# An edge network that copies its projected source rows from a table in SBUF instead of loading windows from HBM

## The edit

`tab_b` is loaded once into SBUF as a table with one block of 128 columns for each bucket, on 112 partitions. It takes the place of `xs` and the first part of `hs`; so `xs` is stored to HBM (`parked_d`) group by group in the record stage, and comes back in the node stage. In the edge stage VectorE copies each tile's block from the table to the slot that TensorE reads, three quads ahead, with four slots in place of eight. SyncE loads records for two quads at a time and no windows. The list of buckets now holds places in units of 16 columns, from which both column numbers are computed.

```diff
-        xs = sb("xs", [P, NP])
-        hs = sb("hs", [P, NP])
+        xh = sb("xh", [P, 2 * NP])
+        xs, hs = xh[:, 0:NP], xh[:, NP:2 * NP]
...
-                link(v.tensor_scalar(base_i, base_f, float(BW), None, ALU.mult))
+                link(v.tensor_scalar(base_i, base_f, float(NB - 1), float(UNIT), ALU.min, ALU.mult))
...
                     sp.dma_start(in_group(part_d, q), shared[q % 2]).then_inc(more_in[2 + q % 2].sem, 16)
+                    sp.wait_ge(z2_ready.sem, z2_ready.after(q + 1))
+                    sp.dma_start(in_group(parked_d, q), in_group(xs, q)).then_inc(parked.sem, 16)
...
-        a_win = [hs[:, at[0] + s * RQ * P:at[0] + (s + 1) * RQ * P] for s in range(LR)]
+        PAIR = 2 * RQ
+        blocks = xh[0:BW, 0:NB * P]
+        at[0] = NB * P - NP
+        comb_pair = [in_hs(PAIR * CW) for _ in range(LR // 2)]
+        AR = 4
+        a_all = in_hs(AR * RQ * P)
+        a_win = [a_all[:, s * RQ * P:(s + 1) * RQ * P] for s in range(AR)]
...
+            @block.scalar
+            def _(act):
+                act.dma_start(blocks.rearrange("p (b f) -> p b f", f=P), tab_b.rearrange("(b p) f -> p b f", p=BW))\
+                    .then_inc(table_in.sem, 16)
...
             @block.sync
             def _(sp):
-                def bring(n, s):
-                    first = at_base(n, mybir.EngineType.SP)
-                    sp.wait_ge(pe_z.sem, pe_z.after(n + 1 - LR))
-                    sp.dma_start(in_comb(s)[:, :, BW:], rec_d[bass.ds(n * (RQ * P), RQ * P), :]
-                                 .rearrange("(u e) w -> e u w", e=P)).then_inc(rec_in[s].sem, 16)
-                    for u in range(RQ):
-                        sp.dma_start(tile_of(a_win[s], u)[0:BW, :], tab_b[bass.ds(first[u], BW), :]).then_inc(win_in[s].sem, 16)
+                def bring(m, a):
+                    sp.wait_ge(pe_z.sem, pe_z.after(2 * m + 2 - LR))
+                    sp.dma_start(comb_pair[a].rearrange("e (u w) -> e u w", w=CW)[:, :, BW:],
+                                 rec_d[bass.ds(m * (PAIR * P), PAIR * P), :].rearrange("(u e) w -> e u w", e=P))\
+                        .then_inc(rec_in[a].sem, 16)
...
             @block.vector
...
-                        first = at_base(n - FAR, mybir.EngineType.DVE)
+                        place = places(n - FAR, mybir.EngineType.DVE)
                         v.wait_ge(pe_s.sem, pe_s.after(n - FAR + 1))
                         for u in range(RQ):
-                            cols = F[:, bass.ds(first[u], BW)]
+                            cols = F[:, bass.ds(place[u] * (BW // UNIT), BW)]
...
+                    if inside(n, 3):
+                        place = places(n + 3, mybir.EngineType.DVE)
+                        v.wait_ge(pe_z.sem, pe_z.after(n + 4 - AR))
+                        for u in range(RQ):
+                            last = v.tensor_copy(tile_of(a_win[(s + 3) % AR], u)[0:BW, :],
+                                                 blocks[:, bass.ds(place[u] * (P // UNIT), P)])
+                        last.then_inc(win_ready.sem, 1)
...
             @block.tensor
...
-                        pe.wait_ge(win_in[s].sem, win_in[s].after((h + 1) * (16 * RQ)))
+                        pe.wait_ge(win_ready.sem, win_ready.after(n + 1))
...
-                            last = pe.matmul(z, tile_of(a_win[s], u), tile_of(combT[d], u), start=False, stop=True)
+                            last = pe.matmul(z, tile_of(a_win[s % AR], u), tile_of(combT[d], u), start=False, stop=True)
...
                     sp.dma_start(part_in[q % 4], in_group(part_d, q)).then_inc(more_in[q % 4].sem, 16)
+                    if q >= 2:
+                        sp.wait_ge(back_in[q % 2].sem, back_in[q % 2].after(q // 2 * 16))
+                    sp.dma_start(in_group(xs, q), in_group(parked_d, q)).then_inc(back_in[q % 2].sem, 16)
...
                     v.wait_ge(pe_b.sem, pe_b.after(q + 1))
+                    v.wait_ge(back_in[q % 2].sem, back_in[q % 2].after((q // 2 + 1) * 16))
                     xg = in_group(xs, q)
                     v.tensor_tensor(xg, xg, psB[q % 2], ALU.add).then_inc(dve_c.sem, 1)
```

More of the change, by code:

```diff
@@ L56 @@
 NB = NP // BW
+UNIT = 16
 RW = 18
@@ L99, in build @@
         tab = dram("tab", (NP, D))
-        tab_b = dram("tab_b", (WIN, D))
+        tab_b = dram("tab_b", (NP, D))
+        parked_d = dram("parked_d", (P, NP))
         tab_g1 = dram("tab_g1", (NP, D + HEADS))
@@ L192, in build @@
         rec_in = [sig(f"rec_in{a}", 0) for a in range(LR)]
-        win_in = [sig(f"win_in{a}", 0) for a in range(LR)]
+        parked = sig("parked")
+        table_in = sig("table_in")
+        win_ready = sig("win_ready")
+        back_in = [sig(f"back_in{b}") for b in range(2)]
         got = [sig(f"got{a}", 0) for a in range(LR)]
@@ L429, in _ @@
                 act.dma_start(attr_d[E:EP, :].rearrange("(a b) d -> a (b d)", a=4), F[0:4, 0:(EP - E) * 4]).then_inc(tables_zero.sem, 16)
-                act.dma_start(tab_b[NP:WIN, :], F[:, 0:D]).then_inc(tables_zero.sem, 16)
                 act.dma_start(dstT_d, dstT).then_inc(tables_zero.sem, 16)
@@ L479, in _ @@
                 sp.wait_ge(x_in.sem, x_in.after(32))
-                sp.wait_ge(tables_zero.sem, tables_zero.after(16 * 10))
+                sp.wait_ge(tables_zero.sem, tables_zero.after(16 * 9))
             @block.gpsimd
@@ L1589, in _ @@
                     sp.wait_ge(more_in[2 + b].sem, more_in[2 + b].after(16 * (NG // 2)))
+                sp.wait_ge(parked.sem, parked.after(16 * NG))
                 sp.wait_ge(loads.sem, loads.after(16 * 9))
@@ L1799, in build @@
         dve_s.passed(NT); h1_ready.passed(2); msg_ready.passed(1)
-        loads.passed(16 * 9)
+        loads.passed(16 * 9); parked.passed(16 * NG)
         if stop <= 6: return
@@ L1804, in build @@
         MID, FAR = 2, 4
-        at[0] = 0
-        comb = [in_hs(RQ * CW) for _ in range(LR)]
-        a_win = [hs[:, at[0] + s * RQ * P:at[0] + (s + 1) * RQ * P] for s in range(LR)]
-        attr_w = in_hs(LR * RQ * P)[BW:P, :]
+        PAIR = 2 * RQ
+        blocks = xh[0:BW, 0:NB * P]
+        at[0] = NB * P - NP
+        comb_pair = [in_hs(PAIR * CW) for _ in range(LR // 2)]
+        comb = [comb_pair[s // 2][:, s % 2 * RQ * CW:(s % 2 + 1) * RQ * CW] for s in range(LR)]
         b_rows = [wk[:, s * RQ * P:(s + 1) * RQ * P] for s in range(LR)]
@@ L1811, in build @@
         h1, msg = ([in_hs(RQ * P) for _ in range(2)] for _ in range(2))
-        bases = hs[0:1, at[0]:at[0] + KT].bitcast(I32)
-        in_comb = lambda s: comb[s].rearrange("e (u w) -> e u w", w=CW)
+        bases = in_hs(KT)[0:1, :].bitcast(I32)
+        AR = 4
+        a_all = in_hs(AR * RQ * P)
+        a_win = [a_all[:, s * RQ * P:(s + 1) * RQ * P] for s in range(AR)]
+        attr_w = a_all[BW:P, :]
         starts = ebi[0:1, :].rearrange("a (g u) -> a g u", u=QUAD)
@@ L1819, in _ @@
                 sp.dma_start(attr_w.rearrange("d (u f) -> d u f", f=P),
-                             t["L1_gnn_eW1"][2 * D:, :].unsqueeze(1).broadcast_to([P - BW, LR * RQ, P])).then_inc(loads.sem, 16)
+                             t["L1_gnn_eW1"][2 * D:, :].unsqueeze(1).broadcast_to([P - BW, AR * RQ, P])).then_inc(loads.sem, 16)
                 sp.dma_start(W[0], t["L1_gnn_nW2"]).then_inc(loads.sem, 16)
@@ L1829, in build, with places @@
         loads.passed(64)
-        at_base = lambda n, eng: nc.values_load_multi_w_load_instructions(
-            bases[0:1, bass.ds(n * RQ, RQ)], engines=[eng], min_val=0, max_val=NP,
-            skip_runtime_bounds_check_because="the table holds first nodes of buckets")[1]
+        def places(n, eng):
+            return nc.values_load_multi_w_load_instructions(
+                bases[0:1, bass.ds(n * RQ, RQ)], engines=[eng], min_val=0, max_val=(NB - 1) * UNIT,
+                skip_runtime_bounds_check_because="the list holds places of buckets")[1]
         with nc.Block() as block:
@@ L1836, in _ @@
             def _(sp):
-                def bring(n, s):
-                    first = at_base(n, mybir.EngineType.SP)
-                    sp.wait_ge(pe_z.sem, pe_z.after(n + 1 - LR))
-                    sp.dma_start(in_comb(s)[:, :, BW:], rec_d[bass.ds(n * (RQ * P), RQ * P), :]
-                                 .rearrange("(u e) w -> e u w", e=P)).then_inc(rec_in[s].sem, 16)
-                    for u in range(RQ):
-                        sp.dma_start(tile_of(a_win[s], u)[0:BW, :], tab_b[bass.ds(first[u], BW), :]).then_inc(win_in[s].sem, 16)
-                with sp.Fori(0, NQ // LR) as i:
[L1847 to L1850, removed]
+                def bring(m, a):
[3 more added lines that the diff above has]
+                        .then_inc(rec_in[a].sem, 16)
+                with sp.Fori(0, NQ // LR) as i:
+                    for a in range(LR // 2):
+                        bring(i * (LR // 2) + a, a)
+                for a in range(NQ % LR // 2):
+                    bring(NQ // LR * (LR // 2) + a, a)
```

(21 more changed lines are left out.)

## The computation

```python
def _L1_gnn_ref(x, edge_index, edge_attr, eW1, eb1, eW2, eb2, nW1, nb1, nW2, nb2):
    row, col = (edge_index[0], edge_index[1])
    edge_input = jnp.concatenate([x[row], x[col], edge_attr], axis=-1)
    h = jax.nn.silu(edge_input @ eW1 + eb1)
    m_ij = jax.nn.silu(h @ eW2 + eb2)
    agg = jax.ops.segment_sum(m_ij, row, num_segments=x.shape[0])
    node_input = jnp.concatenate([x, agg], axis=-1)
    update = jax.nn.silu(node_input @ nW1 + nb1) @ nW2 + nb2
    return x + update
...
x = x + _L1_gnn_ref(h, edge_index, edge_attr_16, ...)   # h: layer norm and ReLU of x
```

## Baseline

| what | value |
|---|---|
| time, median of 3 runs (lowest, highest) | 16047.45 us (16047.3, 16052.06) |
| the profiled execution: its time, its span | 16051.48 us, 16049.7 us |
| PE, DVE, ACT, POOL busy over the span | 7552.8, 6627.5, 1597.2, 11511.1 us |

### Its profile

How to read it: one execution, slowest core, us unless ns; L and a number is a source line. 1 busy time by engine, 2 the same in 40 slices (tenths; PEclk the granted TensorE clock), 3 DMA queues, 4 the chain that set the end, 5 groups by cost and what they waited for, 6 DMA issues and landing times. The chain is left out here.

```text
span 16049.7 us, 142973 instructions
## 1 busy us (share of the span) xinstructions
PE 7552.8 (47%) x37282; PEld 5956.4 (37%) x37282; DVE 6627.5 (41%) x14435; ACT 1597.2 (10%) x3978; POOL 11511.1 (72%) x12117
## 2 busy tenths in 40 slices
PE   1233333233334444327777765555555555355555
PEld 1232223222222222117777753333343333234444
DVE  5555553555555433335555542222232222422222
ACT  4000000000000100003333320000000000100000
POOL 4777774777775777777777757777767777477776
PEclk6566665666665555559999975555555555555555
DMA  6322224222222111114444442222222222122222
GB/s 147 79 63 63 63 63 60 55 54 54 54 54 40 22 31 31 28 29 107 106 106 106 106 84 53 53 53 68 50 61 53 53 53 53 49 53 53 53 53 64
DMA packets 1301506, 994.03 MB, mean 62 GB/s; under 512 B 751003, under 2 KB 1121912, under 8 KB 1298942
## 3 DMA queue, kind: packets, MB, share of 16 engines
q0 software_dynamic: 387456, 692.11, 18.9%
q1 hardware_dynamic: 691046, 272.90, 7.6%
q10 hardware_dynamic: 222520, 23.31, 1.1%
HBM read 868.44 MB, written 132.38 MB: 62 GB/s over the span
## 5 line engine op out<-in xcount | busy, mean ns | idle before, releaser
L819 POOL DMA_INDIRECT wk<-tab,srcT x4992 | 4711.0, 944 | 1698.7 <-issue 1519.9
L843 PE MATMUL PS<-wk 128*128 128x128 f32 x9984 | 2568.3, 438 | 2937.2 <-DMA wk<-tab,srcT 2937.2
L920 POOL DMA_INDIRECT hs<-tab_g,srcT x3328 | 3153.1, 947 | 1021.4 <-issue 1003.7
L843 PEld LDWEIGHTS PS<-wk 128*128 128x128 f32 x9984 | 2203.1, 325 | 3562.0 <-DMA wk<-tab,srcT 3560.7
L872 DVE TENSOR_TENSOR F<-F,PS 128x512 f32 x1248 | 859.2, 688 | 4625.7 <-PE PS L843 4625.7
L1861 POOL DMA_INDIRECT wk<-tab,hs x1776 | 1677.3, 944 | 577.9 <-issue 537.9
L1780 POOL DMA_INDIRECT rec_d<-hs x1664 | 1611.9, 969 | 542.0 <-issue 506.2
L1067 PE MATMUL PS<-wk,hs 128*128 128x128 f32 x6656 | 1263.1, 367 | 690.1 <-DVE hs L1096 659.6
L1067 PEld LDWEIGHTS PS<-wk,hs 128*128 128x128 f32 x6656 | 1175.9, 274 | 779.1 <-issue 723.6
L1111 DVE TENSOR_TENSOR F<-F,PS 128x126 f32 x3328 | 951.7, 286 | 660.7 <-ACT hs L1010 183.5
L1767 PE MATMUL PS<-hs 128*128 128x448 bf16 x416 | 224.2, 539 | 1286.5 <-DVE hs L1651 1286.5
(11 more groups left out here) (398 smaller groups left out, 9789.1 us busy)
## 6 DMA issues: line engine op xcount, KB each, us to landing
hs<-tab_b SPq DMA_DIRECT2D x1776, 56.0 KB
wk<-tab,srcT POOLq DMA_INDIRECT x4992, 2.5
hs<-tab_g,srcT POOLq DMA_INDIRECT x3328
wk<-tab,hs POOLq DMA_INDIRECT x1776
rec_d<-hs POOLq DMA_INDIRECT x1664, 2.1
rec_d<-F SPq DMA_DIRECT2D x1, 15984.0 KB, 49.1
hs<-rec_d SPq DMA_DIRECT2D x444, 36.0 KB
hs<-attr_d ACTq DMA_DIRECT2D x208, 64.0 KB
```

Of the source, the lines that this page charges most:

```text
L819: pool.indirect_dma_start(gbuf[g % 4 * QUAD + u], None, table, bass.IndirectOffsetOnAxis(srcT[:, edges_of(k)], 0))\
L843: last = pe.matmul(to, rows[u], onehot[j], start=False, stop=u == QUAD - 1, skip_group_check=True)
L920: pool.indirect_dma_start(gt[n % 2][:, j, :], None, table, bass.IndirectOffsetOnAxis(srcT[:, n * BT + j:n * BT + j + 1], 0)).then_inc(half ...
```

## Timing with the edit

About level: a run takes 0.26% more time than it did.

| | us |
|---|---|
| before, median of 15 runs (lowest, highest) | 16047.45 (16042.26, 16055.82) |
| after, median of 15 runs (lowest, highest) | 16090.77 (16087.55, 16093.03) |
| ratio, 95% interval | 1.0026 (1.0018 to 1.0034) |
| span of the profiled execution, before and after | 16049.7 and 16093.3 |

The account below looks back on a forecast made before the run. The prediction took GpSimd's gathers to bound the edge stage, where the change acts. It summed 16047 + 10 (table load) + 15 (node stage) + 30 (disturbed gathers) = 16102 us, range 16045 to 16420, with slower at 0.57.

Parts of the forecast that it names:

- What bounds the stage, and that the window loads were free to lose: Edge stage: GpSimd's gathers set the pace, 4.98 us a quad; removing 102 MB of window loads gives nothing.
- VectorE has room: Edge stage: with four copies of 0.9 us in all and about 0.5 us more, VectorE needs some 4.5 of 4.98 us.
- The table's load, 10 us: Edge stage's start: the 6.4 MB load delays TensorE's start, but GpSimd runs eight quads (40 us) ahead; 10 us.
- Copies disturbing gathers, 30 us: Edge stage: a gather's single access could hit a VectorE copy, about 30 us; full shut-out of GpSimd would add 400 us.
- The node stage, 15 us: Node stage: xs returns beside part_d on SP's queue; twice the bytes for 14 groups of about 3.4 us cost 15 us.
- The sum of 55 us: Whole kernel: 10 us table load, 15 us node stage and 30 us disturbed gathers, added to 16047 us.
- The stores of xs in the record stage: Record stage: the stores that park xs in HBM are hidden under GpSimd's scatters and add nothing.
- The other way named, 16050 us if copies don't disturb and both loads hide: Whole kernel: strongest way to not slower, 16050 us; chance 0.38 for within 0.2%, 0.05 for faster by more.

## Looking back

### Why the prediction was right in the sum and where its terms were not

**The main cause.** The change is 43.3 us slower (16047.45 to 16090.77 us) mostly because VectorE's new copies, with the one-hot columns behind them, hold up GpSimd's gathers, which set the edge stage's pace: 1,776 gathers took 963 ns in the mean instead of 944, 32.8 us in all. With four copies a quad added to the kernel before, and nothing else, the gathers took 989 ns and the kernel 82 us more. With the copies moved to ScalarE (and the table loaded after the first records) the mean fell to 946 ns and the kernel took 16053.88 us, ratio 1.0004 (0.9994 to 1.0013); with the table loaded late and the copies left on VectorE it took 16077.2 us. The second cause is the table's load, which delayed the first gather by 12.4 us; with it after the first records the kernel was 10 us better.

**What bounds the stage, and that the window loads were free to lose: right.** The forecast was that GpSimd sets the pace and that 102 MB less of loads bring nothing. The DMA engines' share in the edge stage fell from 0.47 to 0.32, and the only waits on the path that got shorter are those at the stage's end, by 3 us together.

**VectorE has room: right.** Forecast was some 4.5 us a quad of 4.98. In 800 us VectorE was busy 535 us and sat in 142 us of short gaps before its additions and copies for 158 quads, 4.3 us a quad; in most of the rest, 150 us, it waited for TensorE.

**The table's load, 10 us: right in size, wrong in mechanism.** The forecast had TensorE start late. In fact GpSimd itself started late: the first records took 26.2 us to come instead of 13.8, beside the table's 6.4 MB.

**Copies disturbing gathers, 30 us: right in size (32.8 measured), by a picture that the runs don't bear out.** The forecast let a gather's one access now and then hit a copy, and gave no working for the 30. The trace shows one gather in four, one each quad, start inside a VectorE run of 1.5 us and take about 73 ns more, nearly all of them (309 of 319) during the one-hot instructions that follow the copies. One-hot columns alone don't do this: with the copies on ScalarE as many gathers (311 of 1,279) started during them, for 10 ns each. Nor does the amount of copying give the size: one spare copy a quad in the kernel before cost 38 us, four cost 82, and four inside the change 33. The size depends also on the exact moment of the start. Gathers that started 0.075 to 0.15 us before VectorE's next instruction took 1033 ns with the copies on VectorE and 990 ns with them on ScalarE; but of the starts during one-hot columns 235 of 309 fell at that moment in the first case, and 52 of 311 in the second. So part of what moving the copies won is a shift of the one-hot columns; how much was not tested apart. That 30 was met is luck.

The Trainium skill ("SBUF — State Buffer", section "SBUF: two separate sides") says that an fp32 copy within SBUF shuts GpSimd out from writing descriptors. By that rule the traces agree that such copies delay gathers (989 ns with four spare ones against 944), though by tens of nanoseconds a gather in the mean; the longest gather of the changed kernel took 2.04 us. The same page ("Who interferes with whom") says that VectorE contends with GpSimd in its two-port modes or with two SBUF inputs, and that `copy` and `tensor_scalar` can both enter such a mode. With the copies written as a multiplication by a column (a `tensor_scalar`), at 285 instead of 227 ns, the gathers rose to 987 ns; that doesn't contradict the page, since the multiplication kept the fast pace of 9 ns for 16 columns more. The rule doesn't say why one-hot columns, also a `tensor_scalar`, cost the gathers so little when alone (946 ns for those that meet them in the kernel before). The page also says that whoever issues first makes the other wait, and that only the port pair shared by VectorE and GpSimd causes contention; the first fits the kernel before, where the one-hot columns took 1.06 instead of 0.84 us, most of it in one begun 0.55 us after the gather, and the gather kept its 0.94; the second fits the 946 ns with the copies on ScalarE.

**The node stage, 15 us: wrong, the term that failed.** The forecast had twice the bytes on one queue slow the 14 groups. It cost nothing: from the first load's issue to the end of the last statistics it took 54.7 us before and after, and VectorE waited 3.8 us for `part_d` as before and never for xs. The loads came at 218 GB/s and ended no wait but that one. The sum of 55 us is 12 us above the measured 43 chiefly by this term; the two others were 5 us too small together, 3 us fewer waits at the edge stage's end were not forecast, and 1.5 us more lie elsewhere. The stores of xs in the record stage, forecast as hidden, cost nothing: the last scatter starts at 7155.7 us, and at 7157.6 before.

**The other way named, 16050 us if copies don't disturb and both loads hide:** about that is what the kernel with the copies on ScalarE and the late table then showed, 16053.88 us. Even so nothing was won, since nothing that was removed had been waited for.

### What to carry to other kernels

Where GpSimd's indirect transfers set the pace, spare time on VectorE is not free for copies within SBUF, however idle VectorE is: one copy of 220 ns for every four gathers cost 38 us here. With the copies on ScalarE the changed kernel was within 5 us of the one before. The price can't be added up from the amount of copying, since it also depends on how the gathers' starts fall among VectorE's instructions; put a spare copy into the kernel and time it. Before taking transfers away, look for a wait that they end last; here 102 MB of them ended none. A bulk load issued just before small loads that gate a stage was cheaper behind them: 14 us less before the first gather and 10 us in all, since the work that runs ahead no longer quite covered the load.

### What the runs showed of the hardware that was not expected

- One spare VectorE copy of 220 ns a quad, whose result nothing waits for, cost 38 us over 444 quads, 86 ns each. It did not make more gathers meet a VectorE copy or one-hot column in their first 0.2 us (290 of 1,258, and 308 of 1,281 without it), but those that did took 1045 ns instead of 946.
- Whether a gather that starts during one-hot columns is lengthened can depend on some 0.05 us: in the changed kernel 1033 ns when it starts 0.075 to 0.15 us before VectorE's next instruction, 945 ns when 0.15 us or more before it.
- A multiplication by a column of ones disturbed gathers more (987 ns) than the shorter plain copy (963 ns) in the same place.
- At the end of the edge stage, before and after, the DMA engines were 0.89 to 0.98 busy at only 39 to 64 GB/s, and gathers landed late; in the node stage they moved 110 and 218 GB/s at shares of 0.35 and 0.62. This was not tested.
